# Two small-head attentions between two passes of window layers: latent weights folded, preparation moved, junctions without a barrier

**Profile.** The page is one execution under the profiler, slowest core; times in us unless marked ns, Lnnn a source line. Parts: engine busy times, 40 slices in busy tenths (PEclk is TensorE's granted clock), DMA queues, the critical chain, the costliest instruction groups (busy, mean ns, idle before and its releaser), DMA issues. The chain is left out here.

```text
span 1894.0 us, 37662 instructions
## 1 busy us (share of the span) xinstructions
PE 1579.9 (83%) x13094; PEld 1119.3 (59%) x13094; DVE 1262.7 (67%) x3810; ACT 1053.6 (56%) x2749; POOL 978.2 (52%) x738
## 2 busy tenths in 40 slices
PE   5999997889999878899887789999976667939795
PEld 4999995556666543344444466666644545626564
DVE  3555554898888744655764798888825987737454
ACT  3655663788888744556433588888842112315332
POOL 1333332988778622324443788787813665542036
PEclk9999998999999987999757999999987888969788
DMA  5000000111111100000000111111100000210012
GB/s 212 1 1 1 1 1 4 29 34 28 28 31 27 26 7 1 1 1 2 1 1 1 25 31 31 32 28 27 33 6 1 0 1 12 46 33 1 1 40 28
DMA packets 41081, 38.62 MB, mean 20 GB/s; under 512 B 21944, under 2 KB 32192, under 8 KB 40512
## 3 DMA queue, kind: packets, MB, share of 16 engines
q1 hardware_dynamic: 35264, 32.02, 6.5%
q0 software_dynamic: 5632, 4.20, 1.8%
HBM read 13.14 MB, written 4.20 MB: 9 GB/s over the span
## 5 line engine op out<-in xcount | busy, mean ns | idle before, releaser
L995 ACT ACTIVATE arena<-ps 128x512 f32<-128x512 f32 (+5 forms) x680 | 366.8, 571 | 311.8 <-PE ps L332 94.5
L1235 ACT ACTIVATE arena<-ps 128x320 f32<-128x320 f32 (+4 forms) x256 | 132.5, 561 | 142.1 <-PE ps L683 139.9
L1151 ACT ACTIVATE arena<-arena,g_small 128x128 f32<-128x128 f32 x512 | 197.8, 391 | 0.5
L2221 POOL TENSOR_TENSOR arena<-arena,consts 128x512 f32<-128x512 f32 (+1 forms) x64 | 93.2, 1456 | 186.8 <-ACT arena L1235 186.7
L1707 DVE CUSTOM_DVE_ANT_0 arena<-ps,consts,g_ss 128x128 f32<-128x128 f32 x512 | 146.8, 341 | 43.3 <-PE ps L526 43.3
L683 PE MATMUL ps<-arena 32*128 32x160 f32 (+4 forms) x1024 | 121.8, 466 | 14.4 <-SPq L2502 4.8
L2271 POOL TENSOR_TENSOR g_ss<-g_ss,consts 128x8 f32<-128x8 f32 x64 | 108.2, 1691 | 44.2 <-DVE g_ss L1737 40.5
L332 PE MATMUL ps<-consts,arena 128*128 128x128 f32 x400 | 76.4, 324 | 56.2 <-DVE arena L1495 13.8
L2332 POOL TENSOR_TENSOR arena<-arena 128x2048 f32<-128x2048 f32 x16 | 86.9, 5442 | 56.7 <-ACT arena L1257 56.7
L1579 DVE TENSOR_REDUCE arena<-arena 128x8 f32<-128x1032 f32 x32 | 39.3, 1228 | 110.4 <-ACT arena L1052 110.4
L2192 POOL TENSOR_TENSOR arena<-arena,consts 128x8 f32<-128x8 f32 x32 | 52.7, 1648 | 114.2 <-DVE arena L1579 114.2
(11 more groups left out here) (257 smaller groups left out, 4240.1 us busy)
## 6 DMA issues: line engine op xcount, KB each, us to landing
arena<-arena SPq DMA_DIRECT2D x112, 128.0 KB, 2.3
weights<-in_w SPq DMA_DIRECT2D x1, 5069.0 KB, 24.4
weights<-in_w SPq DMA_DIRECT2D x1, 2052.0 KB, 12.8
arena<-Y SPq DMA_DIRECT2D x64, 32.0 KB
arena<-Y SPq DMA_DIRECT2D x64, 31.8 KB
consts<-in_c SPq DMA_DIRECT2D x1, 1278.0 KB, 8.8
sorted_rows<-X SPq DMA_DIRECT2D x1, 1024.0 KB, 5.1
X<-sorted_rows SPq DMA_DIRECT2D x4, 256.0 KB, 3.6
```

The costliest lines, as they stand in the source:

```text
L995: copy = lambda o, i: act.activation(o, i, ACT.Copy)
L1151: last = act.activation(g_p[:, n % 2, 4 * hf + i, :], g_sc[:, 4 * hf + i, :], ACT.Exp, scale=-1.0, bias=g_mn[:, h:h + 1], accum_out=g_rs[: ...
L1235: act.activation(b_p[:, U % 2, 2 * gp:2 * gp + 2, at:at + n], ps[:, b:b + 2, 0:n], ACT.Exp, scale=float(HD) ** -0.5).then_inc(s.b_exp, 1)
L2221: pool.tensor_tensor(v, v, m.unsqueeze(1).broadcast_to([P, NG, n]), ALU.mult)\
```

**Old kernel.**

| | us |
|---|---|
| median of 3 runs (lowest to highest) | 1894.65 (1891.13 to 1906.78) |
| profiled execution, its own time | 1895.89 |
| span of its profile | 1894.0 |
| small-head layer, first scores to last residual addition | 720.14 to 1033.90 (1033.21 + 0.69) |

**Reference program.**

```python
D, H, KVH, HD, LAT, WIN = 128, 16, 4, 8, 32, 32
def global_latent_attn(x, wq, w_kv_down, w_k_up, w_v_up, wo):
    q = split_heads(x @ wq, H)
    latent = x @ w_kv_down                         # 128 -> 32 columns
    k = split_heads(latent @ w_k_up, KVH)
    v = split_heads(latent @ w_v_up, KVH)
    q, k = (rope(q, BASE_G), rope(k, BASE_G))
    q, k = (qk_norm(q), qk_norm(k))
    ...                                            # repeat k, v; causal softmax
    return merge_heads(sdpa(q, k, v, causal)) @ wo
def local_gqa_attn(x, wq, wk, wv, wo):             # the same with wk, wv and a window of 32
    ...
x = x + global_latent_attn(rmsnorm(x, norm1_w), ...)
x = x + local_gqa_attn(rmsnorm(x, norm2_w), ...)
...
x = x + _L0_ffn_ref(_layernorm(x), ...)            # the window layers, ahead of this layer and again behind it
```

**Change tried.**

- Latent: `w_kv_down` is transposed and multiplied with `[w_k_up, w_v_up]` once (128 x 64), in the tail of `windows(0)`; each global preparation then projects keys and values from x with that product, as a local one does. The matmul to the latent and its copy on ScalarE fall away.
- Preparation: the projections stand at place 2 (before, 4), and what follows at 3, 4, 6, 7, 8 and 9 (before, 5, 6, 7, 8, 9 and 10). The copies at 11, the transposes at 12 and the keep of q and k at 13 stay. The four copies of the keys at 11 become one instruction. Of the four scaled keeps of the keys, two stay on VectorE at place 13 and two go to ScalarE at place 14, with a semaphore of their own.
- Junction before the small heads: no drain, no clearing of semaphores; each engine waits until the window layers' last rows are added. The layer norm of batch 1 goes from the last step of `windows(0)` to four steps sooner.
- Junction behind them: no barrier either. The layer norm of batch 0 for the next pass, its transposes, their keep on ScalarE and the zeroing of edges are made in units 32 and 33 of the small heads, and `windows(1)` leaves them out.

```diff
# TensorE, prepare
                     if k == 0:
-                        pe.wait_ge(gs.rq, TILES)
-                        pe.wait_ge(gs.rk, TILES)
+                        pe.wait_ge(s.b_downT_in, 1)
+                        mm(ps[:, lo + 1, 0:64], b_downT[:, :], W("b_up")[0:32, :], start=True, stop=True)\
+                            .then_inc(s.b_kvw_ps, 1)
                     transposes(lo, lambda j: Y[:, NT * (k % NB) + j, :]).then_inc(s.b_xT_ps, 1)
-                elif i == 2 and glob:
+                elif i == -1:
+                    pe.wait_ge(gs.rq, TILES)
+                    pe.wait_ge(gs.rk, TILES)
+                    tr(ps[0:32, 1, 0:P], W("b_down"), ident).then_inc(s.b_down_ps, 1)
+                elif i == 2:
                     pe.wait_ge(s.b_hT, k + 1)
-                    need(pe, s.b_kT_in, k)
-                    mm(ps[0:32, lo + 1, :], W("b_down"), xT[:, :], start=True, stop=True).then_inc(s.b_lat_ps, 1)
-                elif i == 4:
-                    pe.wait_ge(s.b_hT, k + 1)
-                    need(pe, s.b_kT_in, k)
-                    if glob:
-                        pe.wait_ge(s.b_lat_in, k + 1)
+                    pe.wait_ge(s.b_kvw_in, 1)
+                    need(pe, s.b_kT_last, 2 * k)
+                    kv = b_kvw[:, :] if glob else W("b_lkv")
...
                     for j in range(NT):
-                        t = slice(j * P, (j + 1) * P)
-                        o = ps[:, lo + 1, 64 * j:64 * j + 64]
-                        if glob:
-                            last = mm(o, b_latT[0:32, t], W("b_up")[0:32, :], start=True, stop=True)
-                        else:
-                            last = mm(o, xT[:, t], W("b_lkv"), start=True, stop=True)
+                        last = mm(ps[:, lo + 1, 64 * j:64 * j + 64], xT[:, j * P:(j + 1) * P], kv, start=True, stop=True)
                     last.then_inc(s.b_kvq, 1)
# TensorE, windows
-                    if at_step(t, -3):
+                    if at_step(t, -3) and (F == 0 or t > -3):
                         turn_y((t + 3) // 4, t)
...
-                    for i in {34: (0, 2), 35: (4,), 38: (12,)}.get(t, ()) if F == 0 else ():
+                    for i in {33: (-1,), 34: (0,), 35: (2,), 38: (12,)}.get(t, ()) if F == 0 else ():
                         prepare(0, i)
# TensorE, small_heads
-                    if r == 0 and j == 0 and gp == 0:
+                    if j == 0 and gp == 0:
                         pe.wait_ge(s.b_qT_in, k + 1)
-                        pe.wait_ge(s.b_kT_in, k + 1)
+                        pe.wait_ge(s.b_kT_in if r < 2 else s.b_kT_last, 2 * k + r % 2 + 1)
...
                 pe.wait_ge(s.b_zero, 1)
+                pe.wait_ge(s.b_kT_last, 2)
...
+                        if U == 33 and j == 1:
+                            pe.wait_ge(gs.ln, 3 * NB + 1)
+                            pe.wait_ge(s.b_exp, 256)
+                            transposes(3, lambda i: Y[:, i, :]).then_inc(gs.yt, 1)
# TensorE; ScalarE, VectorE and GpSimd have the same
                 windows(0)
-                pe.drain().then_inc(batch_done, 1)
             if STAGES >= 3:
-                pe.wait_ge(batch_go, 3)
+                pe.wait_ge(gs.y, GROUPS)
                 pe.sem_inc(batch_seen, 1)
                 small_heads()
-                pe.drain().then_inc(batch_done, 1)
             if STAGES >= 4:
-                pe.wait_ge(batch_go, 4)
# ScalarE, prepare
-                elif i == 3 and glob:
-                    act.wait_ge(s.b_lat_ps, k + 1)
                     if k == 0:
-                        act.wait_ge(gs.pv, TILES)
-                    copy(b_latT[0:32, :], ps[0:32, lo + 1, :]).then_inc(s.b_lat_in, 1)
-                elif i == 7:
+                        act.wait_ge(s.b_kvw_ps, 1)
+                        copy(b_kvw[:, :], ps[:, lo + 1, 0:64]).then_inc(s.b_kvw_in, 1)
+                elif i == -1:
+                    act.wait_ge(s.b_down_ps, 1)
+                    copy(b_downT[:, :], ps[0:32, 1, 0:P]).then_inc(s.b_downT_in, 1)
+                elif i == 6:
...
+                elif i == 14:
+                    act.wait_ge(s.b_kT_in, 2 * k + 2)
+                    for r in range(2, NR):
+                        act.activation(b_kT[:, k % 2, r, :], ps[:, lo + 1, :], ACT.Copy, scale=C("rows", r, r + 1))\
+                            .then_inc(s.b_kT_last, 1)
# ScalarE, windows and small_heads
-                    for i in {34: (1, 3), 36: (7,), 39: (13,)}.get(t, ()) if F == 0 else ():
+                    for i in {33: (-1,), 34: (1,), 36: (6,), 39: (13, 14)}.get(t, ()) if F == 0 else ():
...
+                        if U == 33 and j == 1:
+                            act.wait_ge(gs.yt, GROUPS + 1)
+                            copy(g_hT[0:64, 0, :], ps[0:64, 3, :])
+                            copy(g_hT[64:128, 0, 1:S], ps[64:128, 3, 0:S - 1]).then_inc(gs.hin, 1)
# VectorE, prepare
-                elif i == 5:
+                elif i == 3:
                     dve.wait_ge(s.b_kvq, k + 1)
+                    if k == 0:
+                        dve.wait_ge(gs.pv, TILES)
...
-                    for r in range(NR):
-                        ins = dve.tensor_copy(b_kr[:, :, :, r, :], b_qr[:, :, HB:20, :])
-                    ins.then_inc(s.b_kr, 1)
+                    dve.tensor_copy(b_kr, b_qr[:, :, HB:20, :].unsqueeze(3).broadcast_to([P, NT, NG, NR, HD]))\
+                        .then_inc(s.b_kr, 1)
                 elif i == 13:
                     dve.wait_ge(s.b_tps, k + 1)
-                    for r in range(NR):
-                        ins = ts(b_kT[:, k % 2, r, :], ps[:, lo + 1, :], C("rows", r, r + 1), None, ALU.mult)
-                    ins.then_inc(s.b_kT_in, 1)
+                    for r in range(2):
+                        ts(b_kT[:, k % 2, r, :], ps[:, lo + 1, :], C("rows", r, r + 1), None, ALU.mult)\
+                            .then_inc(s.b_kT_in, 1)
# VectorE, windows and small_heads
-                    fresh = at_step(t, -4) and first < NB
+                    fresh = at_step(t, -4) and F <= first < NB
...
-                    for i in {33: (0,), 35: (5, 6), 37: (8, 9), 38: (11,), 39: (13,)}.get(t, ()) if F == 0 else ():
+                    for i in {33: (0,), 35: (3, 4), 37: (7, 8), 38: (11,), 39: (13,)}.get(t, ()) if F == 0 else ():
                         prepare(0, i)
-                    if F == 0 and t == TILES + 8:
+                    if F == 0 and t == TILES + 4:
+                        dve.wait_ge(gs.y, NB + 2)
                         fresh_rows(1)
...
+                        if U == 32 and j == 1:
+                            dve.wait_ge(s.b_add, NB + 1)
+                            fresh_rows(0)
# GpSimd
+                root4()
+                pool.wait_ge(s.b_pv, 32)
+                zero_edges()
...
-                if i == 10 and k < 2 * NB:
+                if i == 9 and k < 2 * NB:
...
-                stepped_after(pool.memset(g_vx[0:64, 0, :], 0.0))
-                stepped_after(pool.memset(g_kT[:, :, 0:WIN], 0.0))
-                stepped_after(pool.memset(g_hT[64:128, :, 0:1], 0.0))
-                stepped_after(pool.memset(g_h[0:1, 0, 64:128], 0.0))
-                pool.sem_inc(gs.zero, 1)
+                if F == 0:
+                    zero_edges()
# SyncE
                 windows(0)
-                sp.wait_ge(batch_done, 4)
-                sp.sem_clear(batch_done)
                 sp.sem_inc(batch_go, 1)
-            if STAGES >= 3:
-                sp.wait_ge(batch_done, 4)
-                clear()
             if STAGES >= 4:
+                sp.sem_inc(batch_go, 1)
                 windows(1)
```

More of the change, by code:

```diff
@@ L202, in program @@
         b_kr = carve(512).rearrange("p (j g r d) -> p j g r d", j=NT, g=NG, r=NR)
-        b_latT = carve(512)
         b_qT = carve(2 * 512).rearrange("p (k t) -> p k t", k=2)
@@ L211, in program @@
         b_ri = sb("b_ri", [P, NR, NT, NG])
+        b_kvw, b_downT = sb("b_kvw", [P, 64]), sb("b_downT", [32, P])
         b_ms, b_rs = sb("b_ms", [P, NT]), sb("b_rs", [P, 84])
@@ L258, in program @@
             a_kt a_kT a_s a_st a_max a_exp a_raw a_sum a_p a_pt a_pT a_cross a_y a_add a_v a_vin a_wT_ps a_wT a_vo_ps a_vo
-            b_zero b_xT_ps b_hT b_lat_ps b_lat_in b_kvq b_ss b_rn b_qn b_rt b_rope b_kr b_tps b_qT_in b_kT_in
+            b_zero b_xT_ps b_hT b_down_ps b_downT_in b_kvw_ps b_kvw_in b_kvq b_ss b_rn b_qn b_rt b_rope b_kr b_tps b_qT_in b_kT_in b_kT_last
             b_s b_exp b_mask_p b_mask_v b_pv b_o_in b_rT b_div b_oT_ps b_oT_in b_out b_add b_xy
@@ L1412, in _ @@
                 windows(0)
-                act.drain().then_inc(batch_done, 1)
             if STAGES >= 3:
-                act.wait_ge(batch_go, 3)
+                act.wait_ge(gs.y, GROUPS)
                 act.sem_inc(batch_seen, 1)
                 small_heads()
-                act.drain().then_inc(batch_done, 1)
             if STAGES >= 4:
-                act.wait_ge(batch_go, 4)
                 act.sem_inc(batch_seen, 1)
```

(38 more changed lines are left out.)

**Forecast.** Every engine stands still at two junctions, and TensorE sets the small-head layer's pace: 5 + 5 + 11 + 3 = 24 us off 1894.65 gives 1870.5 us, with 1857 to 1884 in 8 of 10 cases.

**After the run.** The kernel now needs 1.4% less time.

The changed kernel takes 1869.3 us (median of 4 runs, 1868.3 to 1875.68), against 1895.02 us for the kernel before (1891.13 to 1906.78). The ratio is 0.9861, with a 95% interval of 0.9813 to 0.991: 1.4% faster, 25.7 us. The profiled execution took 1869.07 us, with a span of 1867.3.

What follows compares the result with a forecast made beforehand.

Steps and rivals of the forecast that it cites:

- The junction before: Between last window rows and first small-head scores: layer norm and barrier leave the path, 4 us, plus 1 in the tail.
- latent round trip in the tail: In the tail of the window layers before the small heads: dropping the latent's round trip saves 1 us.
- The junction behind: Between the small heads' last addition and the next pass's first projection: 8 us saved, drain delayed about 3, net 5.
- The norm moved ahead of the drain: On VectorE, ahead of the copy heading the serial drain: takes about 3.8 us and delays that copy by about 3.
- Inside the layer: Small-head preparations: earlier steps and one key copy save 11 of 22.8 us of TensorE waits; the latent matmul saves 3.
- one debt: TensorE's waits at place 12, 12.8 us for rotated rows and 10.0 for key copies: earlier places save 11 of 22.8.
- The latent: In three preparations: dropping the latent matmul, 1.9 us at half clock, about 1.1 at full, saves 3 us.
- The way to the other side: Small heads: lower clock and ScalarE's waits at place 14 lose 25 us, drain delay doubled, giving 1899; called weak.

**Why the prediction was right, and which of its terms were mis-sized.**

The kernel went from 1895.0 to 1869.3 us; 1870.5 was forecast, with 1857 to 1884 as the range. The forecast was a sum: 5 us off at the junction before the small heads, 5 off at the one behind, 14 off inside the layer. The total came out through terms that were wrong in size. The first was too small and the last too large, and that they offset one another is luck.

**Main cause.** TensorE no longer stands still at the two junctions. With both junctions as changed and the whole preparation as before, the kernel took 1879.4 us: 15.2 of the 25.7 us. With the junction ahead of the small heads alone put back (layer norm in the last step, barrier behind it) it took 1878.3 us, 9.0 more than changed, and with the junction behind the layer alone put back 1873.2 us, 3.9 more. The rest of the gain, 10.1 us, is the preparation inside the layer.

**What the stop ahead of the small heads costs.** The stop itself is 3.7 us of the 9.0; behind it the first four units took 42.1 us at a mean granted clock of 0.80, against 35.9 at 1.00 in the changed kernel. In the profile before, the clock fell to half (1.2 GHz) at 719.7, at the end of 4.76 us in which TensorE did nothing, stayed there for 20.5 us and fell twice more before 767.5. The Trainium skill's page "TensorE: Matmul & The Clock Gate", section "Part 1: The HAM clock gate (the "warmup" mystery)", has a block that follows how busy TensorE has been recently and lets all or half of the pulses through. The trace agrees, with 0.5 and 1.0 as the only levels granted, and half at the end of the stop of 4.76 us. But the stop is not all that sets this clock. Here are the first four units in all eight profiles, by whether TensorE stopped ahead of the second scores and by whether the preparation's steps stand at their new places or at those of before (one execution each):

| first four units, us (granted clock) | no stop | stop |
|---|---|---|
| new places | 35.9 (1.00), 36.0 (1.00), 37.0 (0.95) | 42.1 (0.80), 43.6 (0.80) |
| old places | 42.6 (0.92), 46.3 (0.82) | 51.0 (0.70) |
| all 32 units, new places | 295.3, 295.3, 295.5 | 301.8, 302.3 |
| all 32 units, old places | 301.2, 307.5 | 301.2 |

With the new places the first four units take 6 to 8 us longer with a stop (in the case of 43.6 us the stop, of 2.2 us, lies inside unit 0), and the time stays lost to the end of the layer. With the old ones the first units gained too when the stop went, but by the end of the layer nothing was left of it, as later units ran at a lower clock. So the 15.1 us that the first four units gained in the changed kernel are owed to the missing stop and to the new places together.

**The junction before: forecast 5 us, measured 9.0.** The prediction counted the idle time of the junction (4 us) and a latent round trip in the tail (1 us). The idle time was read rightly. The step that failed is the term missing behind it, the clock of the first units. Its sign stood in the profile before: the first scores took 2.09 us there, at half clock, and the granted clock from 720 to 760 was 0.71; the same eight matmuls take 1.14 in the changed kernel. In the tail ahead of the junction 3.2 us were saved, not 1, and the latent's round trip is not what saved them: with its matmul still in the tail and the rest of the junction as changed the tail took 40.9 us from one window addition to the last, with the folded weights 40.6, and before 43.9. One run of the down projections' matmuls took 4.90 us for 22 records before and 2.90 for 24 after, which is 2.0 of the difference. Why the clock was lower there in the profile before is open.

**The junction behind: forecast 5 us, measured 3.9.** The 8 us between the last addition and the first projection were read rightly (7.98 us, now -0.93). The norm moved ahead of the drain was priced at 3 us and costs 5.3: from the last scores to the last addition the drain takes 14.8 us with it, and 9.5 with the junction behind alone put back. The norm's 3.7 us lengthen the serial drain, and TensorE, which idles 4.02 us behind it, runs the rest of the drain at half clock. The profile before hid this, as its drain ran mostly at half clock already, in 12.5 us.

**Inside the layer: forecast 14 us (11 for the waits and 3 for the latent), measured 10.1.** At place 12 of a preparation TensorE transposes the rotated rows and the copied keys. The prediction took its wait for GpSimd's rotation (12.8 us) and the wait for the key copies (10.0 us) as one debt that earlier places would pay off by half. The rotation's wait did go. But the transposes then waited 14.6 us for the key copy, which had stayed at place 11, behind the mask of that place in VectorE's order, and in the local units 7.0 us for VectorE's copy for an older unit. The total of 22.8 us became 21.6. That it is VectorE's order is shown by the key copy one place sooner: the wait for it fell to 4.8 us and the local units 16 to 27 to 112.3, though the kernel's time stayed (1870.1). The gain comes from the global units, where the waits at place 12 fell from 11.3 to 4.2 us, and from the clock of the first four; with the old places put back the kernel took 1874.5 us, 5.2 more. In the local units 16 to 27 the change lost: 120.5 us against 111.5 before at clocks of 0.73 and 0.71, and 114.2 with the old places. The four traces that have the new places and the key copy at 11 all show 120.5 to 121.3 us there, those with the old places 111.5 to 114.2. Over all 32 units the trace gives the preparation less than the medians do: 301.2 us with the junctions alone changed and 295.3 with everything, 5.9 us.

**Why the local units lost.** Of the 9.0 us TensorE was idle for about half and busy with the same matmuls for the other half (its busy time rose from 92.8 to 97.2 us, of which at half clock from 53.6 to 57.6). Here is a stretch of unit 17 and one of units 18 and 19 in the timeline of the changed kernel (start us, us, engine, line, what, idle before):

```profile
874.85 1.53 POOL L2228 TENSOR_TENSOR arena<-arena,consts 128x640 f32<-128x640 f32 x1 [1.27 <-ACT arena L1239]
...
875.12 1.95 DVE L1653 TENSOR_TENSOR arena<-arena 128x640 f32<-128x640 f32 x1
877.10 0.69 DVE L1825 COPY arena<-ps 128x512 f32<-128x512 f32 x1
...
877.85 1.12 PE L332 MATMUL ps<-consts,arena 128*128 128x128 f32 x4 [2.48 <-DVE arena L1825]
```

```profile
889.99 3.84 DVE L1818 TENSOR_TENSOR arena<-arena,consts 128x640 f32<-128x640 f32 x2
...
891.16 4.06 POOL L2228 TENSOR_TENSOR arena<-arena,consts 128x640 f32<-128x640 f32 x2
...
893.75 1.75 DVE L1678 COPY arena<-arena 128x512 f32<-128x512 f32 x1
895.42 0.68 DVE L1825 COPY arena<-ps 128x512 f32<-128x512 f32 x1
895.55 1.11 PE L332 MATMUL ps<-consts,arena 128*128 128x128 f32 x4 [3.30 <-DVE arena L1678]
```

The squares (L1653), two places sooner, now stand ahead of the copy that TensorE needs next, and they overlap GpSimd's mask: 1.95 us, where the same instruction of preparation 0, with GpSimd idle, takes 0.82. The key copy takes 1.75 us beside GpSimd's masks and 0.42 in preparation 0, where GpSimd is idle. Of VectorE's 64 masks, 12 took over 1.05 us in the changed kernel, 6 before and 5 with the old places. The Trainium skill's page "SBUF — State Buffer", section "Who interferes with whom", says that a VectorE instruction with two SBUF inputs contends with a GpSimd one that reads SBUF, and that the order of issue decides which of the two is blocked. The trace agrees for the squares: GpSimd's instruction starts first and ends at 876.38, and the squares end 0.69 us behind it.

In unit 25 of the same kernel the squares start just ahead of GpSimd's mask. They take 0.82 us, the mask takes 2.13, and TensorE waits far less:

```profile
956.54 0.82 DVE L1653 TENSOR_TENSOR arena<-arena 128x640 f32<-128x640 f32 x1
...
956.64 2.13 POOL L2228 TENSOR_TENSOR arena<-arena,consts 128x640 f32<-128x640 f32 x1 [3.75 <-ACT arena L1239]
...
958.15 1.12 PE L332 MATMUL ps<-consts,arena 128*128 128x128 f32 x4 [0.63 <-DVE arena L1825]
```

So it is the new order together with the contention. Units 17, 21 and 25 of the five traces with the new places are fifteen cases: where the squares took 1.95 us TensorE idled 2.48, where they took 0.82 it idled 0.63. The contention alone is not new and did no harm: before the change the squares of these preparations took 1.80 to 2.08 us, and with the old places 1.80 to 2.09, but nothing that TensorE waited for stood behind them, and it idled 0.00 in these units. With the old places unit 17 takes 7.84 us (11.56 with the new, at clocks of 1.00 and 0.70).

**The latent: forecast 3 us, about 1.9.** At full clock, with the old places in both, the first and the second of the four units that share a preparation take 8.39 and 10.64 us with the latent matmul and 8.03 and 10.37 with the folded weights: 0.63 us for a preparation, in three of them, where the matmul's own 1.1 us had been counted. Why less than the matmul's own time is saved, no run shows.

**The way to the other side.** The prediction named a lower clock in a denser layer. On the whole it did not come: over all 32 units the granted clock was 0.86, and 0.84 before. Units 28 to 31 did run at 0.79 after 1.00, and took 3.4 us more, but the denser preparation is not the reason, as with the junctions alone changed they took 27.7 us at 0.66. The moves at place 14 on ScalarE cost little; it waited 4.2 us in all for VectorE there.

**What is not settled.** Of the 26.7 us between the two profiled executions 7.6 lie behind the change's reach, 6.4 of them where the clock was lower before. The separate pieces (9.0, 3.9 and 10.1) add up to 23.0 of 25.7; measured by what each kernel saved against the kernel before of its own session, they are 10.7, 5.6 and 10.5, which add up to 26.8. Each has an uncertainty of several us: executions of the kernel before on one chip ranged from 1878.18 to 1902.9, and the eight profiles reach one and the same window addition, ahead of everything that was changed, between 672.2 and 677.4 us. Parts of the clock's pattern may be chance, and the medians do not part them from the change.

**What to carry to other kernels.**

Price a stop of the engine that sets the pace by itself and by the clock of what follows; the same instruction's duration on both sides of the stop shows it. Then look whether the gain is still there at the end of the stage, as later stretches can give it back. A step moved sooner on an in-order engine also moves ahead of older work there, and may lie beside another engine's instruction that doubles its time: follow what then stands behind it, not only the wait that it was moved for. Before work is put into a serial drain, the drain's length at full clock is the number to compare with, not the one that was slowed already.

**What the runs showed of the hardware that I had not expected.**

- A stop cost one and a half times its own length again behind it: 4.14 us of stop and 6.2 us of slower units after it, at a mean granted clock of 0.80 for 42 us, against 1.00 without the stop.
- Code that the change does not touch ran 3.0 and 3.4 us faster in two stretches, with the clock at 1.00 for 0.86 and 0.66 for 0.53, when it began some 20 us sooner; one profile of each kernel does not tell a cause from chance here.
- VectorE's product of 128 x 640 elements took 0.82 us alone and 1.95 beside a GpSimd instruction of 1.53 us that had started 0.27 us ahead of it. Where it started 0.10 us ahead of the GpSimd instruction, it took 0.82 and the other one 2.13. A copy of 128 x 512 took 0.42 and 1.75.
